# Reordered last query chunk and double-buffered latent keys in a perceiver block

**Trace summary.** How to read it: one execution, slowest core, us unless ns; L and a number is a source line. 1 busy time by engine, 2 the same in 40 slices (tenths; PEclk the granted TensorE clock), 3 DMA queues, 4 the chain that set the end, 5 groups by cost and what they waited for, 6 DMA issues and landing times. The chain is left out here.

```text
span 1291.6 us, 25536 instructions
## 1 busy us (share of the span) xinstructions
PE 1227.7 (95%) x8066; PEld 983.2 (76%) x8066; DVE 993.0 (77%) x2649; ACT 816.4 (63%) x1691; POOL 779.2 (60%) x607
## 2 busy tenths in 40 slices
PE   6999967899999999999999999879999997899998
PEld 5777746799999999999999998667788785444444
DVE  6656646877777777787777777399999997888885
ACT  5533327877787787777777876334555455566665
POOL 5223338988878878888788786045555454344342
PEclk9999988999999999999999999889999999999999
DMA  7526775444444444444444444341111110000000
GB/s 268 205 97 225 250 232 173 151 139 140 149 140 142 150 135 150 145 135 152 140 145 148 135 153 156 127 151 50 49 49 49 53 45 1 9 25 24 24 16 33
DMA packets 109448, 153.77 MB, mean 119 GB/s; under 512 B 8912, under 2 KB 83024, under 8 KB 107344
## 3 DMA queue, kind: packets, MB, share of 16 engines
q1 hardware_dynamic: 109392, 153.05, 36.5%
HBM read 119.46 MB, written 33.55 MB: 118 GB/s over the span
## 5 line engine op out<-in xcount | busy, mean ns | idle before, releaser
L1201 PE MATMUL ps<-wvo,yt 128*128 128x512 f32 x768 | 216.8, 408 | 2.0 <-DVE yt L948 2.0
L874 POOL TENSOR_TENSOR stage<-stage,rinv 128x1024 f32<-128x1024 f32 x64 | 121.3, 1895 | 95.5 <-ACT stage L1057 88.2
L1049 ACT ACTIVATE stage<-stage,nb 128x257 f32<-128x257 f32 x256 | 127.5, 500 | 71.7 <-DVE nb L962 71.7
L1201 PEld LDWEIGHTS ps<-wvo,yt 128*128 128x128 f32 x768 | 132.8, 190 | 21.8 <-DVE yt L948 2.6
L1649 PE MATMUL s_ps<-self_wqkv,s_xnt 128*128 128x512 f32 x576 | 144.3, 405 | 3.1 <-ACT s_xnt L1563 1.8
L857 POOL TENSOR_TENSOR queries_or_context<-cx,queries_or_context 128x1028 fp32r<-128x1028 f32 x63 | 138.5, 2198 | 0.1
L1649 PEld LDWEIGHTS s_ps<-self_wqkv,s_xnt 128*128 128x128 f32 x576 | 107.6, 191 | 30.2 <-ACT self_wqkv L1620 1.8
L1158 PE MATMUL ps<-kvt,qn 128*128 128x256 f32 x768 | 124.7, 285 | 2.5 <-POOL qn L868 2.5
L1158 PEld LDWEIGHTS ps<-kvt,qn 128*128 128x128 f32 x768 | 109.8, 191 | 8.6 <-POOL qn L868 3.3
L1134 PE MATMUL ps<-queries_or_context,wkvc 128*128 128x258 f32 x768 | 104.8, 287 | 10.6 <-PEq L318 10.6
L1797 POOL TENSOR_TENSOR f_hq<-f_h,negmagic 128x2048 bf16<-128x2048 f32 x15 | 54.0, 3598 | 96.9 <-ACT f_h L1898 96.9
(11 more groups left out here) (226 smaller groups left out, 3146.6 us busy)
## 6 DMA issues: line engine op xcount, KB each, us to landing
cx<-in_ctxT SPq DMA_DIRECT2D x64, 514.0 KB, 4.1
qn_d<-stage SPq DMA_DIRECT2D x8, 2048.0 KB, 6.4
stage<-qn_d SPq DMA_DIRECT2D x128, 128.0 KB, 2.3
stage<-qr_d SPq DMA_DIRECT2D x128, 128.0 KB, 2.7
stage<-in_Wffn SPq DMA_DIRECT2D x64, 192.0 KB, 2.8
stage<-in_Wffn SPq DMA_DIRECT2D x16, 768.0 KB, 4.6
qr_d<-ln_buf SPq DMA_DIRECT2D x32, 256.0 KB, 4.5
ln_buf<-in_x SPq DMA_DIRECT2D x16, 256.0 KB, 5.7
```

The costliest lines, as they stand in the source:

```text
L874: pool.tensor_tensor(pr[:, u, :, 0:LM], pr[:, u, :, 0:LM], rinv[:, u, :].rearrange("p (a b) -> p a b", b=1).to_broadcast([P, 4, LM]), ALU. ...
L1049: last = act.activation(pr[:, u, g, :], pr[:, u, g, :], ACT.Exp, bias=nb[:, u, g:g + 1], scale=-1.0, accum_out=rsum[:, u, g:g + 1])
L1201: last = pe.matmul(CB, yt[:, ty, b, k, :], wvo[:, a, head(k), :], start=(k + i == 0), stop=(k == H - 1 and i == 2))
```

**Starting point.**

| | us |
|---|---|
| median of 3 runs | 1293.56 (1293.0 to 1294.42) |
| the profiled execution, its own time | 1293.35 |
| its span | 1291.6 |
| TensorE busy (matmul) | 1227.7 (95%) |
| VectorE busy | 993.0 (77%) |
| ScalarE busy | 816.4 (63%) |
| GpSimd busy | 779.2 (60%) |
| mean granted TensorE clock | 0.985 of full speed |

**Task.**

```python
kv_c = kv @ W_kvc                      # 64 x 257 x 128
q_c = q @ W_dq
q_nope = q_c @ W_uq                    # 16 heads, plain part
q_rope = _rope(q_c @ W_qr)             # 16 heads, rotary part
k_nope, v = kv_c @ W_uk, kv_c @ W_uv
k_rope = _rope(kv_c @ W_kr)
scores = (q_nope . k_nope + q_rope . k_rope) / sqrt(192)
attn = softmax(where(window, scores, -1e30))
out = (attn . v) @ W_o
```

**Modification.** In the last query chunk TensorE takes the rotary banks 0 to 3 with the first four plain banks, 4 and 5 with the second four and 6 and 7 ahead of the third four; the last four plain banks come alone. The sync engine stores the last chunk in the order plain 0, rotary 0, rotary 1, plain 1, and ahead of these it loads the first sequence's queries, which ScalarE and GpSimd split still in the query stage; the layout of the rotary queries in DRAM follows. The context of the first sequence is split earlier in the chunk. In the key stage the latent keys have two buffers: TensorE makes those of the next sequence between the two halves of the scores, and VectorE splits them ahead of the masked scores. Buffers and semaphores of the queries move to the enclosing function.

```diff
-        qr_d = nc.dram_tensor("qr_d", (R, 2, B, 8 * LQ), F32).ap()
+        qr_d = nc.dram_tensor("qr_d", (R, 2, 2, B, 4 * LQ), F32).ap()
...
+def load_queries(sp, qs, qn_l, qr_l, qn_d, qr_d, n, u):
+    for g in range(2):
+        sp.dma_start(qn_l[:, 256 * g:256 * g + 256], qn_d[g, :, bass.ds(n, 1), :].rearrange("p a n -> p (a n)")).then_inc(qs.qn_in[u], 16)
+    for d in range(2):
+        sp.dma_start(qr_l[64 * d:64 * d + 64, :].rearrange("r (w g n) -> r w g n", w=2, g=2),
+                     qr_d[:, :, :, bass.ds(n, 1), :].rearrange("r w g a n -> r w g (a n)")).then_inc(qs.qr_in[u], 16)
+
+
+def queries_high(act, qs, qn_l, qr_l, loads, u):
+    act.wait_ge(qs.qn_in[u], 2 * loads)
+    act.copy(qs.qn[:, u, 0, :], qn_l).then_inc(qs.qnh_s, 1)
+    act.wait_ge(qs.qr_in[u], 2 * loads)
+    act.copy(qs.qrt[:, u, :], qr_l).then_inc(qs.qrh_s, 1)
+
+
+def queries_low(pool, qs, qn_l, qr_l, m, u):
+    pool.wait_ge(qs.qnh_s, m + 1)
+    pool.tensor_tensor(qs.qn[:, u, 1, :], qn_l, qs.qn[:, u, 0, :].bitcast(F32), ALU.subtract).then_inc(qs.qnl_s, 1)
+    pool.wait_ge(qs.qrh_s, m + 1)
+    pool.tensor_tensor(qs.qrt[0:R, u, :], qr_l[0:R, :], qs.qrt[0:R, u, :].bitcast(F32), ALU.subtract).then_inc(qs.qrl_s, 1)
...
+    first_qn, first_qr = cx[:, 0, 0:512], cx[:, 0, 512:1024]
...
+                def store_plain(c, g, h0, h1):
+                    sp.wait_ge(qn_cp, 16 * c + 8 * g + h1)
+                    sp.dma_start(qn_d[g, :, bass.ds(16 * c, 16), LQ * h0:LQ * h1],
+                                 qn_st[:, g, :, h0:h1].rearrange("p b h q -> p b (h q)")).then_inc(qn_out[g], 16)
+
+                def store_rotary(c, g):
+                    sp.wait_ge(qr_sum, 8 * c + 4 * (g + 1))
+                    for i in range(4):
+                        a, w = i // 2, i % 2
+                        sp.dma_start(qr_d[HR * a:HR * a + HR, w, g, bass.ds(16 * c, 16), :],
+                                     qr_st[HR * i:HR * i + HR, g].rearrange("p b j q -> p b (j q)")).then_inc(qr_out[g], 16)
+
                 def store(c):
                     for g in range(2):
-                        sp.wait_ge(qn_cp, 16 * c + 8 * (g + 1))
-                        sp.dma_start(qn_d[g, :, bass.ds(16 * c, 16), :], qn_st[:, g].rearrange("p b h q -> p b (h q)")).then_inc(qn_out[g], 16)
-                        sp.wait_ge(qr_sum, 8 * c + 4 * (g + 1))
-                        for i in range(4):
-                            a, w = i // 2, i % 2
-                            sp.dma_start(qr_d[HR * a:HR * a + HR, w, bass.ds(16 * c, 16), 128 * g:128 * g + 128],
-                                         qr_st[HR * i:HR * i + HR, g].rearrange("p b j q -> p b (j q)")).then_inc(qr_out[g], 16)
+                        store_plain(c, g, 0, 8)
+                        store_rotary(c, g)
                 store(0)
-                with sp.Fori(1, CH) as c:
+                with sp.Fori(1, CH - 1) as c:
                     store(c)
                 sp.wait_ge(k_in, 48)
+                for g in range(2):
+                    sp.wait_ge(qn_out[g], 16)
+                    sp.wait_ge(qr_out[g], 64)
+                sp.wait_ge(cxl_s, 1)
+                load_queries(sp, qs, first_qn, first_qr, qn_d, qr_d, 0, 0)
+                store_plain(CH - 1, 0, 0, 8)
+                store_rotary(CH - 1, 0)
+                store_rotary(CH - 1, 1)
+                store_plain(CH - 1, 1, 0, 8)
                 for u in range(2):
                     sp.wait_ge(qn_out[u], 16 * (CH - u))
...
                         if isinstance(c, int) and c == CH - 1 and j == 4:
+                            queries_low(pool, qs, first_qn, first_qr, 0, 0)
+                        if isinstance(c, int) and c == CH - 1 and j == 0:
...
-                        act.wait_ge(qn_done, 16 * c + k + 1)
-                        if isinstance(c, int) and c == CH - 1 and k == 4:
+                        if isinstance(c, int) and c == CH - 1 and k == 0:
                             act.wait_ge(cx_in[0], 16)
                             act.copy(cxs[:, 0, 0, :, 0:LK], cx[:, 0, :].rearrange("p (c n) -> p c n", c=DC)).then_inc(cxh_s, 1)
+                        if isinstance(c, int) and c == CH - 1 and k == 4:
+                            queries_high(act, qs, first_qn, first_qr, 16, 0)
+                        act.wait_ge(qn_done, 16 * c + k + 1)
                         if k % 8 == 0:
...
+                def queries(c, first, plain, second, tail_first):
+                    for j in first:
+                        rotary_queries(c, j)
+                    if tail_first:
+                        for j in first:
+                            rotary_tail(c, j)
+                    for k in plain:
+                        plain_queries(c, k)
+                    for j in second:
+                        rotary_queries(c, j)
+                    for k in plain:
+                        plain_tail(c, k)
+                    for j in (*(() if tail_first else first), *second):
+                        rotary_tail(c, j)
+
+                for c in range(CH - 1):
                     for i in range(4):
-                        for j in range(2 * i, 2 * i + 2):
-                            rotary_queries(c, j)
-                        for k in range(4 * i, 4 * i + 4):
-                            plain_queries(c, k)
-                        for k in range(4 * i, 4 * i + 4):
-                            plain_tail(c, k)
-                        for j in range(2 * i, 2 * i + 2):
-                            rotary_tail(c, j)
-
-
-def key_stage(nc, ctx, e, x_mid, qn_d, qr_d, ident, wsum, wvo, wkvc, wkr, tk, iota, seg_i, identr, cx, cx_in, area, cxs, cxh_s, cxl_s, qn_out, qr_out,
+                        queries(c, range(2 * i, 2 * i + 2), range(4 * i, 4 * i + 4), (), False)
+                queries(CH - 1, (0, 1), range(0, 4), (2, 3), True)
+                queries(CH - 1, (4, 5), range(4, 8), (), False)
+                queries(CH - 1, (6, 7), range(8, 12), (), True)
+                queries(CH - 1, (), range(12, 16), (), False)
...
-    kvt = sb("kvt", [P, 2, LK + 1], F32R)
+    kvt2 = sb("kvt", [P, 2, 2, LK + 1], F32R)
...
-                        for g in range(2):
-                            sp.dma_start(qn_l[:, u, 256 * g:256 * g + 256], qn_d[g, :, bass.ds(n, 1), :].rearrange("p a n -> p (a n)")).then_inc(qn_in[u], 16)
-                        if not early:
                             sp.wait_ge(qrl_s, n - 1)
-                        for d in range(2):
-                            sp.dma_start(qr_l[64 * d:64 * d + 64, u, :].rearrange("r (a n) -> r a n", a=2),
-                                         qr_d[:, :, bass.ds(n, 1), :].rearrange("r a b n -> r a (b n)")).then_inc(qr_in[u], 16)
+                        if not (early and s == 0):
+                            load_queries(sp, qs, qn_l[:, u], qr_l[:, u], qn_d, qr_d, n, u)
                         if not early:
...
                 pool.memset(e.power[:], -0.5).then_inc(e.set_s, 1)
                 pool.tensor_copy(cxs[:, 1, :, :, LK:LK + 1], ident[:, 0:2 * DC].rearrange("p (a c n) -> p a c n", a=2, n=1))
-                queries_low(0, 0)
+                context_low(1, 1)
                 pool.wait_ge(dist_s, 1)
                 pool.wait_ge(qn_out[1], 16 * (TILES // 4))
                 window(0)
-                context_low(1, 1)
                 pair(0)
...
-                def latent_keys(n, j):
+                def latent_keys(n, j, u):
+                    kvt = kvt2[:, u]
...
-                        if s == 7 and not (isinstance(p, int) and p == PAIRS - 1):
+                        lastp = isinstance(p, int) and p == PAIRS - 1
+                        if s == 7 and not lastp:
                             window_centres(p + 1)
-                        latent_keys(n, j)
+                        rotary_keys(n)
                         if one:
                             inverse(n - 1, 1 - u)
-                        rotary_keys(n)
...
                         weight_sum(p, n, s)
+                        if not (lastp and s == 7):
+                            latent_keys(n + 1, (j + 1) % 4, 1 - u)
                         masked_scores(n, u)
...
+                latent_keys(0, 0, 0)
...
+                            after(act, s_done, 2 * n)
+                            queries_high(act, qs, qn_l[:, (s + 1) % 2], qr_l[:, (s + 1) % 2], loads, (s + 1) % 2)
...
-                queries_high(0, 16, 0)
...
                             out_product(t - 2, two_tiles, SECOND[j], SECOND[j] + 2)
+                        if not (lastp and s == 7):
+                            latent_keys(n + 1, 1 - u)
                         rotary_scores_wait(n)
                         for g in (0, 2):
                             rotary_scores(u, g)
                             latent_scores(u, g + 1)
                             rotary_scores(u, g + 1).then_inc(s_done, 1)
-                        if not (lastp and s == 7):
-                            latent_keys(n + 1, 1 - u)
```

(55 more changed lines are left out.)

**Effect.** New time over old: 1.0134, so slower.

The changed kernel takes 1311.36 us (median of 4 runs, 1310.01 to 1312.64) against 1293.99 us before: ratio 1.0134, interval 1.0120 to 1.0149. That is 17.4 us slower, outside the range given. The profiled execution spans 1309.0 us against 1291.6.

A forecast was written before the change was run, and what follows sets the result against it. It took TensorE's idle gap at the border and its waits in early key steps as the gains, with TensorE never idle from the eighth step: 1293.6 - 6.7 - 2 - 2.5 + 6 = 1288.4 us; predicted 1288, range 1279 to 1300.

The forecast's parts named there:

- The ring in the later steps: Key stage from the eighth step: a cycle of waits takes 9.77 us against 9.60; counted 0.1 us a step, 6 us lost.
- moves the exponentials 1.6 us later: Key stage: VectorE splits the next keys before the masked scores, so these and ScalarE's exponentials behind them come 1.6 us later.
- TensorE's second probability bank waits: Key stage: this bank waits for the copy of the turned keys, which stands behind the exponentials; counted 0.1 us a step.
- The forecast's way to slower: Later key steps at 9.9 us each: 17 us lost against 11 gained, 1299 us; chance of slower 0.28.
- The border: Between query and key stages: TensorE's idle gap, ending at 188.3 us, closes near 181.6 us, 6.7 us gained.
- GpSimd's last rotary add 7 us sooner: End of the query stage: with the last rotary banks ahead of the last eight heads, the add ending at 183.3 us comes sooner.
- a last store of 0.35 us: At the border: the plain store that then comes last issues in 0.35 us.
- the 181.6 us at which the forecast closed the border: Query to key stage: the time near which TensorE's gap was to end, for 6.7 us gained.
- The first and the early steps: Start of the key stage: some 2 us gained in the first step, perhaps 0.5 us in each of five early ones, 2.5 us.
- each early step gets shorter: Early key steps of 8.85 us, where TensorE waits for keys: perhaps 0.5 us gained from each of five, 2.5 us.
- The clock didn't hold in the shorter gap: Border and first step: a clock that may hold was part of some 2 us gained, with queries split ahead and earlier latent keys.
- earlier keys can gain nothing in the later steps: Key stage from the eighth step: TensorE is not idle and a step takes 9.60 us, so earlier keys gain nothing.

**Why the prediction was wrong.**

The prediction was 1288 us, from 6.7 us gained at the border between the stages, 2 us in the first step, 2.5 us in the early steps, and 6 us lost in the later ones. It gave 1279 to 1300 us. The kernel took 1311.4 us, 17.4 us more than before.

**The main cause was not in the sum at all.** The step that failed is that the sum has no term for where VectorE's loop lies in its program: it put this at nothing, without a reason, and it was worth 16.4 us. VectorE pauses 4.9 to 5.4 us at each of the five jumps back of its key loop, and TensorE loses 3.3 us each time: 16.4 us. The change moves five instructions of VectorE (the first split of the keys) ahead of the loop, so the loop starts at the 386th instruction of its program instead of the 381st. With the whole change and five other instructions fewer ahead of the loop the kernel took 1295.0 us, without a pause; with five idle memsets added ahead of the loop of the kernel before, and nothing else, that kernel went from 1294.0 to 1318.8 us with five pauses, 22.0 us of it in the stretch that holds them. In all four kernels that start the loop at 386 or, with 24 memsets added, at 410 VectorE pauses, and the queue q14 brings 50 or 51 packets of instructions; in the four that start it at 381 (the kernel before, the query part alone, and two forms of the whole change with five memsets fewer) it doesn't pause, and q14 brings 25. That is five more packets of 8 KB (0.41 less 0.20 MB by 25) a jump. From 400 to 720 us the four with pauses move 19 to 21 such packets and the four others none: instructions are fetched again in every round. The Trainium skill, "Runtime: NRT & Kernel Launch", section "Instruction fetch mechanics", has the rule: a taken branch whose target lies outside the window of two pages of instructions has to fetch its page before it goes on. The trace agrees, with up to 5.4 us of idle time ended by "issue" and the added packets beside it. The figures of that section of the Trainium skill, blocks of 16 KiB or 256 instructions and a window of two of them, would by my estimate let a loop of 273 be bad at some 17 starts in 256; measured, 386 and 410 are both bad, 24 apart, and the packets on q14 are of 8 KB, not 16. So the blocks or the window that count here are smaller, or the program holds more instructions than were counted. Which, no run here tells.

**The ring in the later steps: the size was right by luck, the place was not.** The prediction said that the split ahead of the masked scores moves the exponentials 1.6 us later, and that TensorE would wait 0.1 us a step at its second probability bank, for ScalarE's copy of the turned keys. In the whole change with five memsets fewer, which has no pauses, the 56 steps from the keys of sequence 7 to those of 63 take 543.87 us against 538.01 before. These 5.9 us are as many as forecast, but they lie in 14 steps of 0.45 us and not in 57 of 0.1. One step in four VectorE adds a residual behind the low part of the output, which waits 0.37 us for ScalarE's output copy, and TensorE's output product waits 0.32 us for the residual; the step takes 10.1 us instead of 9.67. With the add moved ahead of that wait the kernel took 1290.3 us instead of 1295.0, and the 56 steps 538.45 us. That the output copy comes late because the exponentials do is read from the order of ScalarE's work and not tested: the one run that put the masked scores back ahead of the split formed a slower ring of its own (1360.8 us). The failed step is "TensorE's second probability bank waits": without the pauses it does so only in five early steps. The forecast's way to slower, that ring at 9.9 us in every step, did not come either: away from the jumps three steps in four stay at 9.5 to 9.6 us.

**The border: 4.5 us, not 6.7.** The prediction had GpSimd's last rotary add 7 us sooner and a last store of 0.35 us. The gap ended at 183.82 us instead of 188.32. The add came 4 us sooner (179.35 us), because GpSimd has the low parts of the first queries to make ahead of the last four adds, from 169.88 to 172.40 us, 2.5 us that the forecast left out. The plain store took 0.99 us, and it could not have begun much sooner had the add come in time: with the last plain banks at the end of the chunk ScalarE's last copy of them ended at 181.62 us, where before it ended at 179.34, and the store began at 182.20. So the 181.6 us at which the forecast closed the border was the end of that copy, with store and start of the block still to come. With the key stage put back as before, the part in the query stage alone made the kernel 5.9 us faster, 1288.1 us: this half of the change is sound.

**The first and the early steps: 4.5 us forecast, 0.6 measured.** The forecast read the waits of TensorE for the keys (before, 7.1 us in six for their rotary low part, 1.9 us in three for their split) as time that two buffers give back. They did go, all but 0.7 us, but TensorE now takes the next keys ahead of the second score half, and in the early steps the context that they need isn't split by GpSimd yet. The timeline after:

```profile
197.54 2.17 POOL L912 TENSOR_TENSOR queries_or_context<-cx,queries_or_context 128x1028 fp32r<-128x1028 f32 x1 [0.27 <-ACT queries_or_context L1089]
...
199.76 2.85 PE L1179 MATMUL ps<-queries_or_context,wkvc 128*128 128x258 f32 x12 [2.71 <-POOL queries_or_context L912]
```

Five such waits take 5.4 us in all, and now they hold back the scores as well. The 0.6 us hide a gain and a loss, which the starts of the rotary-key matmuls show, as these kept their place in the step: the first step went from 11.67 to 7.22 us, 4.45 gained where the forecast had 2, and the next six from 52.75 to 56.61 us, 3.86 lost where it had 2.5 gained. The failed step is that each early step gets shorter.

The clock didn't hold in the shorter gap: it fell 3.1 us after the last matmul, to 1.2 GHz, where before it fell 4.4 us after it. But it came back some 9.6 us sooner, at 193.1 us and not at 202.6, and was low again only from 199.9 to 203.3 us. This is a part of what the first step gained; how much is not measured apart.

**The claim that earlier keys can gain nothing in the later steps** was right: TensorE was busy there before, at 9.60 us a step, and with both losses taken away the 56 steps behind the keys of sequence 7 take 538.45 us against 538.01.

The terms as measured add up: 1294.0 - 4.5 at the border - 0.6 up to the seventh step + 5.9 in every fourth step + 16.4 at the jumps = 1311.2 us, against 1311.4.

**What to carry to other kernels.**

In a kernel with loops, compare the idle time at the jumps back (ended by "issue", once a round, on one engine) and the packets of the instruction queues before anything else: a few instructions added ahead of a loop can cost more than the change itself, here 24.9 us for five memsets, 22.0 of it where the pauses are, and dropping as many others cured it here. Work that is pulled forward on an engine without idle time gained nothing here, and what it pushed back on its neighbours landed on the step that had an extra task, so follow the delay through each kind of step. Test the halves of a double change apart: one of these was worth 5.9 us by itself (1288.1 us), and both together, with the pauses and the wait of the residual add mended, took 1290.3 us, so the two buffers gave nothing.

**What was not expected of the hardware.**

The pause at a jump back was 3.5 to 3.8 us in the kernel before with five memsets, 4.9 to 5.4 in the changed kernel, and 5.2 to 7.3 with the loop 24 instructions further on. The queue q14, whose added packets came with VectorE's pauses, moved packets of 8 KB (25 for 0.20 MB), q8 packets of 16 KB (31 for 0.51 MB).

The granted clock fell at about 182.2 us before and 182.8 us after, though the last query matmul ended some 2 us later in the changed kernel: about 4.4 and 3.1 us of idle time, so the idle time at the fall was not the same. In the kernel before with five memsets it fell behind four of the five jumps (0.57 of full speed from 351 to 355 us) and not behind the second (1.00 from 432 to 436), though TensorE had stood for 2.68 us at the first and 2.63 at the second.
